# Per-head copies of projected keys and queries made by transfers inside SBUF, in two attention layers

**Profiler page.** The page is one execution under the profiler, slowest core; times in us unless marked ns, Lnnn a source line. Parts: engine busy times, 40 slices in busy tenths (PEclk is TensorE's granted clock), DMA queues, the critical chain, the costliest instruction groups (busy, mean ns, idle before and its releaser), DMA issues. The chain is left out here.

```text
span 1198.6 us, 27359 instructions
## 1 busy us (share of the span) xinstructions
PE 1056.1 (88%) x10502; PEld 791.5 (66%) x10502; DVE 772.6 (64%) x2408; ACT 692.2 (58%) x1399; POOL 101.9 (9%) x177
## 2 busy tenths in 40 slices
PE   5989999998999999988888878789997888888998
PEld 2666577566757789965554556579986444556888
DVE  3686487478548756668999944544342899995322
ACT  1566367366547733358888934234443888885344
POOL 2000000000000010010100022111110111000000
PEclk9999999999999999998999987779998899998999
DMA  4600000000000000040000000000001200000000
GB/s 145 168 18 2 1 2 2 1 1 2 2 1 2 2 28 1 1 140 2 2 2 2 2 1 0 1 2 1 1 1 32 75 2 2 2 2 1 6 5 10
DMA packets 24576, 20.18 MB, mean 17 GB/s; under 512 B 5799, under 2 KB 20351, under 8 KB 24319
## 3 DMA queue, kind: packets, MB, share of 16 engines
q1 hardware_dynamic: 24446, 18.43, 5.2%
HBM read 17.90 MB, written 0.52 MB: 15 GB/s over the span
## 5 line engine op out<-in xcount | busy, mean ns | idle before, releaser
L1103 ACT ACTIVATE prob<-prob,negmax 128x512 f32<-128x512 f32 x256 | 171.8, 724 | 5.1 <-DVE negmax L1442 4.1
L943 PEld LDWEIGHTS ps<-big,keysT 128*128 128x128 f32 x1184 | 144.7, 192 | 6.9 <-DVE keysT L1677 3.1
L1363 DVE CUSTOM_DVE_ANT_0 prob<-ps,bias 128x768 f32<-128x768 f32 x128 | 121.2, 952 | 43.4 <-PE ps L662 43.2
L943 PE MATMUL ps<-big,keysT 128*128 128x128 f32 x1184 | 146.5, 275 | 1.5 <-DVE keysT L1677 1.4
L1442 DVE CUSTOM_DVE_ANT_0 prob<-ps,bias 128x512 f32<-128x512 f32 x192 | 124.7, 687 | 17.3 <-PE ps L747 15.4
L1235 ACT ACTIVATE keysT<-ps,bup_f 128x256 f32<-128x256 f32 x244 | 102.1, 479 | 55.6 <-PE ps L919 55.4
L1052 ACT ACTIVATE prob<-prob,negmax 128x768 f32<-128x768 f32 x128 | 120.0, 938 | 15.1 <-DVE negmax L1363 9.2
L919 PE MATMUL ps<-xnT,big 128*128 128x256 f32 x448 | 107.1, 384 | 5.9 <-ACT keysT L1235 5.9
L1687 DVE SCALAR_TENSOR_TENSOR X<-ps,comb,X 128x128 f32<-128x128 f32 x192 | 57.3, 344 | 78.5 <-PE ps L943 76.1
L662 PE MATMUL ps<-keysT,qm 64*128 64x512 f32 (+1 forms) x512 | 98.9, 503 | 8.1 <-DVE qm L1348 2.9
L699 PE MATMUL ps<-probT,vals 128*64 128x128 f32 x1536 | 98.0, 277 | 2.8 <-DVE probT L1371 2.8
(11 more groups left out here) (199 smaller groups left out, 1538.4 us busy)
## 6 DMA issues: line engine op xcount, KB each, us to landing
big<-in_L_ffn_We_dram SPq DMA_DIRECT2D x2, 1024.0 KB, 7.0
big<-in_L_ffn_W_dram SPq DMA_DIRECT2D x2, 1024.0 KB, 7.9
ctx_tok<-in_ctx_dram SPq DMA_DIRECT2D x4, 256.0 KB, 3.0
wkv<-in_L_xattn_Wkv_dram SPq DMA_DIRECT2D x1, 1024.0 KB, 5.0
big<-in_L_ffn_We_dram SPq DMA_DIRECT2D x8, 128.0 KB, 5.9
big<-in_L_ffn_rw_dram SPq DMA_DIRECT2D x1, 1024.0 KB, 6.0
big<-in_L_ffn_sw_dram SPq DMA_DIRECT2D x2, 512.0 KB, 8.4
X<-in_x_dram SPq DMA_DIRECT2D x4, 128.0 KB, 3.3
```

The costliest lines, as they stand in the source:

```text
L943: m = mm(ps[:, 4 + n % 2, P * k:P * k + P], hT[:, u % 8 // 2, u % 2, P * k:P * k + P], w, start=(c == 0), stop=(c == nch - 1))
L1103: f(p, p, ACT.Exp, bias=negmax[:, u % 32:u % 32 + 1], scale=-1.0).then_inc(s[t + "_exped"], 1)
L1363: v.tensor_tensor_reduce(out=prob[:, u % 4, 0:nk], in0=sc, in1=bias0[:], scale=-scale, scalar=NEVER, op0=ALU.add, op1=ALU.min, accum_out=n ...
```

**Old kernel.**

- time, median of 3 runs: 1198.69 us (1198.61 to 1200.28)
- profiled execution: time, span: 1200.48 us, 1198.6 us
- TensorE busy: 1056.1 us (88%)
- VectorE busy: 772.6 us (64%)
- ScalarE busy: 692.2 us (58%)
- GpSimd busy: 101.9 us (9%)
- granted TensorE clock, mean: 0.958
- stretch 500 to 515 us, last element of the first mixture: TensorE, VectorE busy: 15.00, 8.83 us

**Task.**

```python
def _L1_xattn_ref(query, key, value, mask, Wq, Wk, Wv, Wo, bo):
    q = _split_heads(query @ Wq.T)          # 16 heads of 8
    k = _split_heads(key @ Wk.T)
    v = _split_heads(value @ Wv.T)
    scores = jnp.einsum('bhqd,bhkd->bhqk', q, k) / jnp.sqrt(jnp.float32(HEAD_DIM))
    scores = jnp.where(mask, scores, jnp.float32(-jnp.inf))
    attn = jax.nn.softmax(scores, axis=-1)
    out = jnp.einsum('bhqk,bhkd->bhqd', attn, v)
    out = out.transpose(0, 2, 1, 3).reshape(query.shape[0], q.shape[2], D_MODEL)
    return out @ Wo.T + bo
...
x = x + _L0_ffn_ref(_layernorm(x, axis=-1), ...)
x = x + _L1_xattn_ref(_layernorm(x, axis=-1), ctx_1024, ctx_1024, mask_1x1xSxS2_bk0, ...)
...
x = x + _L2_ffn_ref(_layernorm(x, axis=-1), ...)
x = x + _L3_xattn_ref(_layernorm(x, axis=-1), ctx_1024, ctx_1024, mask_BxS2_bf1, ...)
```

**Patch.** Keys and queries of an element are projected by one matmul each for all heads, with the columns of the weights reordered so that the heads lie by twos. ScalarE writes the leading part, VectorE the rest, each as one tile; SyncE then issues 48 transfers an element from these tiles to the layout that the scores read (4 per group of heads for the keys, 8 for the queries), and the scores wait for the transfers. The queries' other rows are zeroed once. The masked queries on GpSimd and the constants for the split fall away. The first element's keys, queries and values are projected in the last element of the mixture before. The jobs between the pairs (next element's normalization, values, router of the layer after) stand at other pairs.

```diff
+        wqk = {t: wkv0[:, 2 * D * n:2 * D * n + 2 * D].rearrange("p (w d) -> p w d", w=2) for n, t in enumerate(("a1", "a3"))}
...
-        hT = keysT[:, 0:4, 0:512].rearrange("p a (b c) -> p a b c", b=2)
+        hT = vals[:, 3:5, :].rearrange("p a (s b c) -> p (a s) b c", b=2, c=S)
...
+        k_parts = sb("k_parts", [P, 2, S2], F32R)
+        q_parts = sb("q_parts", [P, 2, S], F32R)
...
+        N_SENT = {"k": 16 * 4, "q": 16 * 8}
+
+        def turn_of(t, r):
+
+            return r + (ELEMENTS if t == "a3" else 0)
+
+        def projected(r, what):
+
+            return 3 * r + "kqv".index(what) + 1
+
+        def parted(r, what):
+
+            return 2 * r + "kq".index(what) + 1
...
+            def send(t, r, what, g):
+
+                if r:
+                    sp.wait_ge(s[t + "_scores"], 2 * PAIRS * (r - 1) + 8 * g + 8)
+                elif t == "a1":
+                    sp.wait_ge(s["q_zeroed"], 1)
+                sp.wait_ge(s[t + "_parted"], parted(r, what))
+                for k in range(4):
+                    if what == "k":
+                        sp.dma_start(kst[k:P:4, g, :].bitcast(F32), k_parts[32 * g:32 * g + 32, k % 2, :].bitcast(F32))                             .then_inc(k_sent[g], 16)
+                        continue
+                    for b in range(2):
+                        sp.dma_start(qst_m[4 * b + k:P:8, 2 * g + b, :].bitcast(F32),
+                                     q_parts[32 * g + b:32 * g + 32:2, k // 2, :].bitcast(F32)).then_inc(q_sent[g], 16)
+
+            def send_first(t):
+                for what in "kq":
+                    for g in range(4):
+                        send(t, 0, what, g)
+
+            def send_later(t):
+                for r in range(1, ELEMENTS):
+                    for g in range(4):
+                        for what in "kq":
+                            send(t, r, what, g)
+
+            send_first("a1")
...
+            send_later("a1")
+            send_first("a3")
...
-            def masked_queries(t, r, lo, hi):
-
-                for h in range(lo, hi):
-                    pool.wait_ge(s[t + "_ev_dve"], added(r, h // 2, False))
-                    if r:
-                        pool.wait_ge(s[t + "_scores"], 2 * PAIRS * (r - 1) + 8 * (h // 2) + 8)
-                    nc.gpsimd.tensor_scalar(qst_m[:, h, :], qst[:, h // 2, :], lane32[:, h % 2:h % 2 + 1], 1.0,
-                                            ALU.mult, ALU.mult).then_inc(s[t + "_qm"], 1)
...
+                    nc.gpsimd.memset(qst_m[:].bitcast(F32), 0.0).then_inc(s["q_zeroed"], 1)
...
-            def stack(t, r, g, keys):
-
-                for k in range(4):
-                    m = mm(stacked_at(r, g, keys)[32 * k:32 * k + 32, :], w_four[t][:, 1 if keys else 0, 4 * g + k, :],
-                           ctxT[r] if keys else xnT[:, r % 2, :], start=True, stop=True)
+            def project(t, r, what):
+
+                if what == "v":
+                    for k in range(CT):
+                        m = mm(ps[:, 7, P * k:P * k + P], ctxT[r][:, P * k:P * k + P], wqkv[t][:, 2, :], start=True, stop=True)
+                elif what == "k":
+                    m = mm(ps[:, 7, 0:S2], wqk[t][:, 1, :], ctxT[r], start=True, stop=True)
+                else:
+                    m = mm(ps[:, 7, 0:S], wqk[t][:, 0, :], xnT[:, r % 2, :], start=True, stop=True)
                 m.then_inc(s[t + "_proj"], 1)
...
-                    pe.wait_ge(s[t + "_ev_dve"], max(added(0, 1, True), added(r, c, True)))
-                    pe.wait_ge(s[t + "_qm"], HALF * r + h + 1)
+                    pe.wait_ge(k_sent[c], N_SENT["k"] * (turn_of(t, r) + 1))
+                    pe.wait_ge(q_sent[c], N_SENT["q"] * (turn_of(t, r) + 1))
...
+                    if 1 <= r < ELEMENTS and i == 4:
+
+                        pe.wait_ge(s[t + "_parted"], parted(r, "q"))
+                        pe.wait_ge(s["x_done"], before(t, max(r - 1, 0), "x_done"))
+                        project(t, r, "v")
+                    if r < ELEMENTS and i == 5:
+
+                        pe.wait_ge(s[t + "_ev_act"], projected(r, "v"))
+                        turn_x(*(after if r == ELEMENTS - 1 else (t, r + 1)))
+                    if r == ELEMENTS - 1 and i == 8:
+                        route(*after)
+                    if r < ELEMENTS - 1 and i == 8:
+
+                        pe.wait_ge(s["xnT"], before(t, r + 1, "xnT") + 1)
+                        project(t, r + 1, "k")
+                    if r < ELEMENTS - 1 and i == 9:
+
+                        pe.wait_ge(s[t + "_parted"], parted(r + 1, "k"))
+                        project(t, r + 1, "q")
+                    if 1 <= r < ELEMENTS and i == 12:
+
+                        if r == ELEMENTS - 1:
+                            pe.wait_ge(s[after[0] + "_logit"], 1)
+                        else:
+                            pe.wait_ge(s[t + "_parted"], parted(r + 1, "q"))
                         turn_normalized(r - 1, 7)
...
+            def project_first(f, t, what):
+
+                if what == "k":
+                    if t == "a1":
+                        pe.wait_ge(s["w_ordered"], 2)
+                        pe.wait_ge(ctxT_loaded, 16 * ELEMENTS)
+                    pe.wait_ge(s[f + "_logit"], ELEMENTS)
+                    if f == "f2":
+                        pe.wait_ge(s["f2_sh"], ELEMENTS)
+                elif what == "q":
+                    pe.wait_ge(s["xnT"], before(t, 0, "xnT") + 1)
+                else:
+                    pe.wait_ge(s[t + "_parted"], parted(0, "q"))
+                project(t, 0, what)
...
+                        if after[0] in ("a1", "a3"):
+
+                            pe.wait_ge(s[after[0] + "_parted"], parted(0, "k"))
                         turn_x(*after)
                     if (t, r) == ("f0", 0) and g == 7:
                         constant_out()
                     if after and g == 3:
                         route(*after)
+                    if after and after[0] in ("a1", "a3") and g in (0, 4, 6):
+                        project_first(t, after[0], "kqv"[(0, 4, 6).index(g)])
...
+                        part(t, r, "v")
+                    if r < ELEMENTS and i == 5:
+                        ready_tokens(*(after if r == ELEMENTS - 1 else (t, r + 1)))
+                    if r < ELEMENTS - 1 and i == 8:
+                        part(t, r + 1, "k")
+                    if r < ELEMENTS - 1 and i == 9:
+                        part(t, r + 1, "q")
...
-            def stacked(t, r, g, keys):
-
-                act.wait_ge(s[t + "_proj"], evicted(r, *last_of(r, g, keys)))
-                if r and keys:
-                    act.wait_ge(s[t + "_scores"], 2 * PAIRS * (r - 1) + 8 * g + 8)
-                elif r:
-                    act.wait_ge(s[t + "_qm"], HALF * (r - 1) + 2 * g + 2)
-                j = 1 if keys else 0
-                dst, src = (kst if keys else qst)[:, g, :], stacked_at(r, g, keys)
+            def part(t, r, what):
+
+                act.wait_ge(s[t + "_proj"], projected(r, what))
+                if what == "v":
+                    nc.scalar.copy(vals_pad[:, :, :, 0:8], ps[:, 7, :].rearrange("p (k h i) -> p k h i", k=CT, i=8)) \
+                        .then_inc(s[t + "_ev_act"], 1)
+                    return
+                if turn_of(t, r):
+
+                    for sent in (k_sent if what == "k" else q_sent):
+                        act.wait_ge(sent, N_SENT[what] * turn_of(t, r))
+                j = "qk".index(what)
+                dst, src = (k_parts[:, 0, :], ps[:, 7, 0:S2]) if what == "k" else (q_parts[:, 0, :], ps[:, 7, 0:S])
                 if t == "a3":
-                    ins = f(dst, src, ACT.Identity, bias=bqk3_split[:, j, g:g + 1], scale=split[:, j:j + 1])
+                    ins = f(dst, src, ACT.Identity, bias=bqk3[:, j:j + 1])
                 else:
-                    ins = f(dst, src, ACT.Copy, scale=split[:, j:j + 1])
+                    ins = nc.scalar.copy(dst, src)
                 ins.then_inc(s[t + "_ev_act"], 1)
...
+                    if after and after[0] in ("a1", "a3") and u in (2 * nch, 6 * nch):
+                        part(after[0], 0, "kq"[(2 * nch, 6 * nch).index(u)])
...
-                    if p < 2:
-                        for g, keys in EARLIER[4 + 2 * p:6 + 2 * p]:
-                            stacked(t, 0, g, keys)
-                    for job in later_jobs(p - 1):
-                        stacked(t, *job)
+                    if r < ELEMENTS - 1 and i == 9:
+                        part(t, r + 1, "k")
+                    if r < ELEMENTS - 1 and i == 10:
+                        part(t, r + 1, "q")
                     if p >= 2:
                         copy_turned(p - 2)
                     c, k = divmod(p - per - 2, per)
...
                         normalize(c)
                     if 1 <= r < ELEMENTS and i == 2:
                         add_output_bias(r - 1)
-                    if 1 <= r < ELEMENTS and i == 11:
```

(160 more changed lines are left out.)

42 lines of the change are left out of this document (2 added, 40 removed).

**After the run.** Change in run time: -3.3%.

The changed kernel takes 1159.57 us (median; 1157.64 to 1161.78) against 1198.65 us before: a ratio of 0.9673, 95% interval 0.9653 to 0.9693, or 39 us less. The profiled executions differ by 38.6 us of span (1198.6 and 1160.0).

What follows compares the result with a forecast made beforehand. VectorE was taken to bound the second and fourth attention: 33 us less there, some 4.5 us given back in the mixtures, less perhaps 1.5 us of routing, sum -30 us; forecast 1169 us, 8 times in 10 between 1157 and 1187.

Steps and rivals of the forecast that it cites:

- VectorE ends the attentions: Second and fourth attention: about 92% of each is VectorE's own work; 14.5 and 15.9 us less, divided by 0.92, saves 33 us.
- ScalarE, TensorE and GpSimd lose work as well: Second and fourth attention: ScalarE and TensorE lose at least as much in proportion, GpSimd's masked queries go; no time counted.
- Routing drawn forward: Routing work done earlier takes perhaps 1.5 us off the time given back in the mixtures.
- Given back in the mixtures: Last element of each mixture before: two projections and four value matmuls more, 2.3 us each, some 4.5 us in all.
- The transfers land in time: The copies, 48 transfers an element, have tens of microseconds and should land in time.
- The other side: Less TensorE work lowers the granted clock in the attentions: 357 us instead of 327, kernel about 1233 us; slower given 0.07.

**Why the prediction was right in direction and size, and wrong in its terms.**

The main cause: in the loops of the second and fourth attention VectorE and TensorE share the pace, and the change took work from both; it could take it without paying at the layers' starts because the first element's projections and transfers were moved into the mixture before. In the traces the two loops lost 29.1 of the 38.6 us. With work like the removed put back on both engines and on ScalarE, none of it awaited by anyone, 20.9 us of the loops came back and the kernel took 1184.9 us instead of 1159.6; with the first element's projections and transfers put back behind the mixture it took 1188.7 us.

That the forecast of 30 us less came within 10 us of the measured 39 is in part luck: its one large term was too large, and what it had left out made up for that.

- *VectorE ends the attentions, and the 30.4 us of additions that leave it, divided by its busy share of 0.92, are the gain (33 us).* This step was mis-sized. With 20 us of subtractions, by the same count of instruction lengths, put back alone on VectorE, the two loops lengthened by 12.9 us and the kernel took 1176.3 us: 0.65 us for each, not 1.09. At that rate the 30.4 us would be worth some 20 us (an estimate). VectorE's busy time in the loops fell by 19.7 us, not by 30.4: two key and two query additions of each layer, 4.7 us, had stood in the starts, the instructions overlap a little, and the next router's work came in.
- *ScalarE, TensorE and GpSimd lose work as well (at no price).* For TensorE that failed. With 21.9 us of its removed matmuls alone put back the loops lengthened by 12.3 us at the same VectorE work, and the kernel took 1174.2 us. VectorE's 92% did not mean that the other 8% were out of reach, nor that TensorE at 84% was out of play: VectorE's idle time in the loops was 25.0 us before, 15.6 after, and 27.3 with the matmuls back, because scores queue behind what TensorE is given ahead of them. For ScalarE no price was right as far as it was tried: with 10.8 of its 26.9 us put back alone the kernel took 1158.3 us and the loops were 0.2 us longer. GpSimd's masked queries were not put back; in the trace before, GpSimd waited 141 us for VectorE in the second attention, and the wait list of TensorE there names VectorE, not GpSimd, ahead of the scores.
- *No term for the starts.* The prediction counted the first element's additions as VectorE work and missed that they stood in a chain, projection, split, addition, scores. From the end of the mixture to the first masked tile it took 4.6 and 6.2 us before and 0.7 and 1.0 after: 9.2 us.
- *No term for the waits of that chain inside the loop.* Of the 29.1 us in the loops 20.9 came back with the three engines' work together. The other 8.2 are not shown by a run. Part may be work that was not put back (VectorE's busy time was still 3.5 us below the kernel before, TensorE's 7.8, ScalarE's 13.0), part the jobs that stand at other pairs now, which were not tried; and the trace has a candidate: TensorE waited 8.9 us in the second attention and 10.4 in the fourth for VectorE to empty a bank of a projection, and 2.6 and 2.8 after.
- *Routing drawn forward, 1.5 us.* The ends are 5.2 us shorter together. Before, VectorE made the next router's choice (from 1091.7 to 1093.5 us in the fourth attention) between the last masked tile and the last copies that TensorE waited for; after, that work lies inside the loop. There it is VectorE's work again, so the net is less than 5.2; it was not tried alone.
- *Given back in the mixtures, 4.5 us.* The stages ahead of the two attentions are 2.2 and 2.6 us longer. Of the first, 0.8 us went when the projections were taken out of the mixture again. The second is within the spread: the same instructions between the second and fourth attention took 222.1 us in one run and 229.5 in another.
- *The transfers land in time.* True as the kernel stands, with one wait of 1.7 us, but not by a wide margin, and only because of the head start. With the first element's projections and transfers put back behind the mixture's end the kernel took 1188.7 us, 29 us more: the first masked tile came 12.4 and 13.3 us after the border, and the loops, too, lost 11.9 us, with waits for transfers that came late (7.5 us in one). Without the head start the copies by transfer, sent in this order, gave 10 us, not 39.
- *The other side: the granted clock falls for long stretches, VectorE is busy only 75% in them, and the kernel takes 1233 us.* (By its own terms the remaining VectorE work is 268.5 us, not 267, which changes little.) It did not come: the granted clock in the loops fell only from 0.96 and 0.95 to 0.93. At 1.2 GHz early in the second attention (531.4 to 538.2 us, before weights times values begin) a pair came every 2.3 us, against 2.0 us between 545.1 and 547.1 at 2.4 GHz. Later in the loop a low stretch costs more: 16 matmuls of weights times values took 1.93 us at 1.2 GHz (at 544.3 us in the kernel before) and 1.07 at 2.4 GHz (at 544.0 us in the changed one). What the small fall cost in all no run shows.

The Trainium skill, "Perfetto Trace Analysis", section "Identifying the Most-Contended Engine", says to find the engine with the highest occupancy and to optimize it first; TensorE it judges by the busy share of its weight loads and by its share of the peak instead. In the second attention before, that is VectorE (92%, against 52% for the weight loads, 81.19 of 156.14 us), and 15.5 us of busy time put back on it cost 12.9; but 21.9 us put back on TensorE cost 12.3, so the measurement says that the engine with the highest occupancy was not the only one to count.

**What to carry to other kernels.**

Where two engines wait for each other by turns, as TensorE and VectorE do here over the score tiles (18.3 and 6.2 us in the second attention after), both can pace the loop: price the work that leaves each of them, and test it by putting each share back alone as work that nobody waits for. The layout made by many small transfers cost its issuing queue here (28 us an element) rather than bandwidth; count the issues, and give the first tile's chain a place in the stage before, or much of the gain goes back at the start and in the loop behind it (29 of 39 us here).

**What the hardware showed.**

SyncE took 0.59 us to issue one of the small transfers (median of 128 with 64 KB and of 256 with 16 KB alike), and a transfer landed 1.8 us (16 KB) or 2.1 us (64 KB) after its issue, by the medians. The 48 of an element are thus 28 us of SyncE's queue, in a loop where an element takes about 36 us (143.0 / 4), while the mean DMA share in the loops was 0.21 to 0.24, the mixtures' weights among it. The size of the transfer made no difference to the median issue, so the number of transfers set the queue's time. Right behind the mixture's weights the issue was slower: with the head start gone, four took 8.04 us there and 2.46 at the start.

The Trainium skill, "DMA: Bandwidth & Descriptors", section "Issuing engines are not separate DMA queues", calls the sequencer's time to initiate a transfer "usually small relative to the DMA itself". In this trace it was about a third of the time to landing (0.59 of 1.8 us), and with the head start gone the eight issues of the first group's queries (4.96 us) were the longest piece of the start.
